# The 5x5 convolution of the queries moves wholly to TensorE, and an image's turn is cut at another place

## The chip, the cores and the metric

The kernel runs on one core of one Trainium2 chip. The metric is the device time of one execution in microseconds (us); lower is better. Of the kernel before there are three timed executions, and one more that the hardware profiler recorded. The names of the engines are those of the profile: PE is TensorE's matmuls (PEld its weight loads), DVE is VectorE, ACT is ScalarE, POOL is GpSimd, SP is the queue that issues the DMAs.

## What is computed

A block over 16 images of 128 channels and 32x32 pixels, in fp32. Each image goes through a convolutional part, then through an attention with relative positions and a mixture of experts over its 1024 tokens. Only the convolutional part is touched here:

```python
x = x + bn(dwconv(x, dw0_w, 1), dw0_bn)               # depthwise 3x3
x = ffn(x, ffn0_w1, ffn0_bn1, ffn0_w2, ffn0_bn2)
x = x + window_attn(x, ...)                           # windows of 7x7, padded to 5x5 windows
x = x + bn(dwconv(x, dw1_w, 1), dw1_bn)
x = ffn(x, ffn1_w1, ffn1_bn1, ffn1_w2, ffn1_bn2)

def cga(x, ...):                                      # inside window_attn, for each window
    f = bn(einsum('bhcxy,hoc->bhoxy', heads, qkv_w))  # queries, keys, values
    q, k, val = f[:, :, :KD], f[:, :, KD:2 * KD], f[:, :, 2 * KD:]
    q = bn(dwconv(q, qdw_w, 2), qdw_bn)               # depthwise 5x5 within the window
    attn = softmax(einsum('bhcn,bhcm->bhnm', q, k) * KD ** -0.5 + bias)
    out = einsum('bhdm,bhnm->bhdn', val, attn)
    return pw(relu(out), proj_w, proj_bn)
```

## The kernel before

The program has five phases, one after the other, each closed by a barrier of all engines. The first, `conv_phase`, is the convolutional part. It takes the first 1122.7 us of the profiled span, and the change lies in it alone.

Inside it the images go one after the other through a software pipeline. Each engine runs the same turn for image n, as `turn(n)`: turns 0, 14 and 15 are written out, turns 1 to 13 are one loop. An engine runs its instructions strictly in the order in which its `turn` names them; semaphores couple the engines. No planner is at work: what PE does in a turn is the order of the calls in its `turn`, and the tiles of PSUM go round in that same order. There are four tiles of two banks each (`tile[0..3]`), each use (an "item") takes the next one, and PE may fill a tile only when its item of four places before has been read out (`tile_used`). The items are named by their work:

- Q, K0, K1: queries and keys, products of the image in windows (`xw`) with `w_qk`;
- C0 to C3: the part of the 5x5 convolution that PE does; 4, 4, 4 and 1 of the 13 slots, a slot being two windows, one in the upper and one in the lower channels;
- G: the group mean for the normalization of image n + 2;
- S0 to S3: scores; V0, V1: values; T0 to T3: transposes of the softmax weights; A0, A1: weights times values; P0, P1: projection;
- F0a, b, c and F1a, b, c: the two feed-forward nets (a and b fill two halves of `hidden`, c reads both).

In the turn of image n PE goes through Q K0 K1 C0-C3 of image n, G of n + 2, S V of n, F0 of n + 1, T A P of n, F1 of n - 1. F0's result `branch` is copied by ACT into `x2` and then cut into windows, `xw`, from which the next turn's Q reads (`into_windows`).

The 5x5 convolution of the queries is shared. ACT writes the normalized queries into `qp`, with a border of zeros, 11 numbers a row. DVE does 14 of the 25 taps, each one instruction over 128 x 819 numbers (`convolve` with `qconv_chain`, lines 1651 and 1653). PE does 11 taps as products with diagonal 128x128 matrices (`tap_products`, line 1862) of the shifted view of `qp`. DVE then adds PE's sums to its own (line 1732), and the scores can begin.

SP issues the DMAs in order. A turn of SP is: the load of `x` of image n + 3, once the group normalization of image n + 2 has read the buffer; the store of image n - 1; the load of `xo`, the image that the last net adds; and nine writes of an empty region (`pad`) of 520 KB each, which later phases need.

Of the kernel before, what the change touches and what calls it, by code (L numbers as in the profile page):

```python
# [1267 lines left out]
QTAPS_PE = 11  # L1268
EPS = 1e-5
BN = ("dw0", "ffn0_in0", "ffn0_in1", "ffn0_out", "q", "k_first", "k_second", "value", "qdw", "proj",  # L1270
# [4 lines left out]
def conv_phase(nc, NB, x_dram, y_dram, bn_dram, taps_dram, qtaps_dram, ffn_in_dram, ffn_out_dram, qk_dram, v_dram,  # L1275
# [9 lines left out]
    with ExitStack() as ctx:  # L1285
# [3 lines left out]
        def sem(name):  # L1289
# [6 lines left out]
        taps, qtaps = sb("taps", [P, 2, 9]), sb("qtaps", [P, 25])  # L1296
# [11 lines left out]
        x2 = sb("x2", [P, NW * WS, NW * WS])  # L1308
        xw = sb("xw", [P, WINDOWS, WIN])
        qp = sb("qp", [P, SLOTS * PITCH + 4, WS + 4])  # L1310
        tap_products = sb("tap_products", [P, QTAPS_PE, P])
# [15 lines left out]
        zero = [xp[:], x2[:], x3[:], qp[:], q[:, SLOTS * QROW:], keys[0][:], keys[1][:], values[:], prob[:], gshift[:, 1:2]]  # L1327
# [21 lines left out]
        qconv_chain = Chain(sem("qconv_step"), 25 - QTAPS_PE)  # L1349
# [4 lines left out]
        first_items = ["G", "G1", "F0a", "F0b", "F0c"]  # L1354
        F0, F1 = ["F0a", "F0b", "F0c"], ["F1a", "F1b", "F1c"]
        main_items = (["Q", "K0", "K1"] + [f"C{j}" for j in range(4)] + ["G"] + [f"S{j}" for j in range(4)] + ["V0", "V1"]
                      + F0 + [f"T{j}" for j in range(4)] + ["A0", "A1", "P0", "P1"] + F1)
        FIRST = len(first_items)
# [11 lines left out]
        def items_of(n):  # L1370

            left_out = (F1 if is_first(n) else []) + (F0 if is_last(n) else []) + ([] if has_after_next(n) else ["G"])
            return [m for m in main_items if m not in left_out]

        def place(n, item):

            if n is None:
                at, whole = first_items.index(item), 0
            elif is_last(n):
                at, whole = FIRST + sum(len(items_of(m)) for m in range(n)) + items_of(n).index(item), 0  # L1380
            else:
                skipped = 0 if is_first(n) else len(F1)
                at, whole = FIRST - skipped + items_of(n).index(item), len(main_items) // NT * n
            return at % NT, whole + at // NT

        LAST_F1 = FIRST + sum(len(items_of(m)) for m in range(NB))

        def last_place(item):
            at = LAST_F1 + F1.index(item)
            return at % NT, at // NT  # L1390
# [33 lines left out]
        def prepared(n, item):  # L1424

            if item == "G" and isinstance(n, int) and n < 2:
                return place(None, ("G", "G1")[n])
            return place(None, item) if is_first(n) else place(n - (2 if item == "G" else 1), item)

        def last_ffn(n, item):  # L1430

            return last_place(item) if is_last(n) else place(n + 1, item)

        @block.sync
        def _(sp):
# [8 lines left out]

            def store(n):
                used(sp, last_ffn(n, "F1c"))
                sp.dma_start(y_dram[n], y[:]).then_inc(stored, 16)

            def turn(n):
                if not (isinstance(n, int) and n >= NB - 3):  # L1450
                    sp.wait_ge(xp_ready, n + 3)
                    sp.dma_start(x[:], x_dram[n + 3]).then_inc(x_loaded, 16)
                if not is_first(n):
                    store(n - 1)
# [6 lines left out]

            turn(0)
# [35 lines left out]
        def _(act):  # L1498
# [9 lines left out]
            def into_windows(n):  # L1508

                used(act, prepared(n, "F0c"))  # L1510
                if not is_first(n):
                    act.wait_ge(x3_ready, n)
                act.activation(x2[:, 0:SIDE, 0:SIDE], image(branch), ACT.Copy).then_inc(x2_ready, 1)
                act.wait_ge(x2_ready, n + 1)
                for row in range(NW):
                    cut = x2[:, row * WS:(row + 1) * WS, :].rearrange("p r (w c) -> p w r c", w=NW)
                    ins = act.activation(xw[:, row * NW:(row + 1) * NW, :].rearrange("p w (r c) -> p w r c", r=WS), cut, ACT.Copy)
                ins.then_inc(xw_ready, 1)

            def ffn(where, number, out, parts="abc"):  # L1520

                for j, item in enumerate("abc"):
                    if item not in parts:
                        continue
                    at = where(f"F{number}{item}")
# [7 lines left out]
            def ffn0(n):  # L1533
                if not is_first(n):
                    act.wait_ge(x2_ready, n)
                ffn(lambda item: prepared(n, item), 0, branch)

            def ffn1(n, parts):
                if "c" in parts and not is_first(n):
                    act.wait_ge(stored, 16 * n)  # L1540
                ffn(lambda item: last_ffn(n, item), 1, y, parts)

            def turn(n):

                at = place(n, "Q")
                filled(act, at)

# [4 lines left out]

                for g in range(2):
# [8 lines left out]


                for v, slots in enumerate((slice(0, SLOTS_HALF), slice(SLOTS_HALF, SLOTS))):
# [3 lines left out]
                    for low in range(2):  # L1568
# [4 lines left out]
                    act.wait_ge(shifted, 2 * n + v + 1)  # L1573
                    act.activation(prob[:, slots, :, 0:WIN], score[:, slots, :].rearrange("p s (h m) -> p s h m", h=HEADS),
                                   ACT.Exp).then_inc(exps_ready, 1)
                if not is_last(n):
                    ffn0(n + 1)
# [16 lines left out]
                if not is_first(n):  # L1594
                    ffn1(n - 1, "ab")
                if not is_last(n):
                    into_windows(n + 1)
                if not is_first(n):
                    ffn1(n - 1, "c")
# [454 lines left out]
```

## Time and profile before

| | us |
|---|---|
| three executions | 4029.28, 4033.24, 4018.17 |
| median | 4029.28 |
| profiled execution | 4038.93 |
| its span | 4036.1 |
| convolutional phase in it | 0 to 1122.7 |

A row of the timeline is one run of equal instructions on an engine: its start, the time from its first start to its last end, the line, the operation, output and inputs, their shape and count, and in brackets how long the engine had stood idle before it and what ended that. An fp32 matmul stands in the trace as two records, so that 44 matmuls are x88.

### The profile page before, as it was taken

The page shows a single profiled execution, that of the slowest core. Times are in us where ns is not written, and L with a number is a line of the kernel's source. Part 1 is how long each engine was busy: PE and PEld are TensorE (multiplying, and loading weights), DVE is VectorE, ACT ScalarE, POOL GpSimd, SP SyncE. Part 2 cuts the span into 40 slices and gives each one's busy share as a digit, 9 for nine tenths or more (in the row PEclk, how much of TensorE's full clock was granted, in tenths as well). Part 3 has the DMA queues.
Part 4 walks back from the last instruction along what each step waited for, and adds up shares of the span by engine and source line. Part 5 has one row for each costly group of instructions (what it writes and reads, how often), then busy time and mean ns, then how long its engine had stood idle before and what let it go on. Part 6 is the DMA issues. An engine that isn't in the chain of part 4 may idle for free. (4 is left out here: it accounts for less than half of the span.)

```text
span 4036.1 us, 74325 instructions
## 1 busy us (share of the span) xinstructions
PE 3284.0 (81%) x26644; PEld 2560.8 (63%) x26644; DVE 2924.7 (72%) x5398; ACT 2212.4 (55%) x3456; POOL 737.9 (18%) x869
## 2 busy tenths in 40 slices
PE   5889898888756568888888888888888886699993
PEld 3566565656445446767766776776767675587872
DVE  7898989998634357767777777787777775577763
ACT  2545545554334346656666666666656663477770
POOL 1000000000000100122122121122121122466660
PEclk9999999999877779988898888899889997899995
DMA  1223131322347599999999999999999994577768
GB/s 50 92 75 121 68 121 68 126 83 97 117 144 290 215 314 363 353 319 342 338 348 344 327 345 334 334 371 332 341 324 332 357 335 150 189 243 238 237 203 333
DMA packets 278691, 980.15 MB, mean 243 GB/s; under 512 B 47524, under 2 KB 53424, under 8 KB 269286
## 3 DMA queue, kind: packets, MB, share of 16 engines
q1 hardware_dynamic: 261094, 942.17, 65.5%
q0 software_dynamic: 17280, 33.87, 2.3%
q8 instruction: 185, 3.03, 0.3%
q14 instruction: 132, 1.08, 0.1%
HBM read 486.23 MB, written 489.85 MB: 242 GB/s over the span
## 5 line engine op out<-in xcount | busy, mean ns | idle before, releaser
L1094 DVE CUSTOM_DVE_ANT_0 att_skewed<-att_score_ps,att_skewed 128x1024 f32<-128x1024 f32 x512 | 625.4, 1222 | 271.7 <-issue 254.2
L956 ACT ACTIVATE att_skewed<-att_skewed,att_neg_max 128x1024 f32<-128x1024 f32 x512 | 588.8, 1150 | 350.8 <-DVE att_neg_max L1094 350.0
L1212 PE MATMUL att_turn_ps<-att_ident,att_skewed 128*128 128x128 f32 x4096 | 594.6, 292 | 110.1 <-ACT att_skewed L956 107.8
L947 ACT ACTIVATE att_rows<-att_wide_ps 128x1152 f32<-128x1152 f32 x512 | 574.1, 1121 | 184.1 <-PE att_wide_ps L1176 182.8
L1212 PEld LDWEIGHTS att_turn_ps<-att_ident,att_skewed 128*128 128x128 f32 x4096 | 497.9, 150 | 278.3 <-ACT att_skewed L956 239.9
L1102 DVE COPY att_turned<-att_turn_ps 128x1024 f32<-128x1024 f32 x512 | 625.2, 1221 | 30.8 <-PE att_turn_ps L1212 30.2
L1176 PE MATMUL att_wide_ps<-att_ps,att_qs 98*128 98x128 f32 (+3 forms) x1920 | 456.8, 361 | 52.6 <-issue 30.1
L1204 PE MATMUL att_score_ps<-att_ks,att_qs 96*128 96x512 f32 x1024 | 382.9, 457 | 21.2 <-DVE att_neg_max L1094 20.1
L1176 PEld LDWEIGHTS att_wide_ps<-att_ps,att_qs 98*128 98x128 f32 x1920 | 327.2, 210 | 108.4 <-issue 66.5
L911 POOL DMA_INDIRECT expert_rows<-att_expert_rows,att_place x256 | 247.1, 965 | 792.0 <-DVE att_place L1052 706.5
L152 POOL DMA_INDIRECT expert_parts<-exp_parts,exp_rows x284 | 300.1, 1057 | 195.2 <-ACT exp_parts L183 129.2
L1862 PE MATMUL conv_tile<-conv_qp,conv_tap_products 128*128 128x252 f32 (+1 forms) x1408 | 276.8, 356 | 0.0
L170 ACT ACTIVATE exp_hid<-exp_hid_ps,exp_weights 128x512 f32<-128x512 f32 x284 | 197.5, 696 | 132.4 <-PE exp_hid_ps L249 132.3
L1862 PEld LDWEIGHTS conv_tile<-conv_qp,conv_tap_products 128*128 128x128 f32 x1408 | 239.0, 189 | 36.9
L1222 PE MATMUL att_tail_ps<-att_turned,att_vals 128*32 128x128 f32 x8192 | 258.4, 280 | 1.3 <-DVE att_turned L1102 1.3
L1222 PEld LDWEIGHTS att_tail_ps<-att_turned,att_vals 128*32 128x32 f32 x8192 | 223.0, 112 | 25.9 <-issue 23.4
L1653 DVE SCALAR_TENSOR_TENSOR conv_q<-conv_qp,conv_qtaps,conv_q 128x819 f32<-128x819 f32 x208 | 223.0, 1072 | 7.3
L210 DVE CAST exp_hidh<-exp_hid 128x512 fp32r<-128x512 f32 x284 | 124.5, 438 | 134.4 <-ACT exp_hid L170 124.7
L1204 PEld LDWEIGHTS att_score_ps<-att_ks,att_qs 96*128 96x128 f32 x1024 | 169.7, 208 | 55.0 <-DVE att_neg_max L1094 42.6
L214 DVE TENSOR_TENSOR exp_hidl<-exp_hid,exp_hidh 128x512 fp32r<-128x512 f32 x284 | 194.0, 683 | 0.0
L1571 ACT ACTIVATE conv_values<-conv_tile 49x1024 f32<-49x1024 f32 (+1 forms) x64 | 53.2, 832 | 253.1 <-PE conv_tile L1887 252.4
L1808 PE MATMUL conv_tile<-conv_hidden,conv_w_out 128*128 128x512 f32 x256 | 129.3, 629 | 60.8 <-ACT conv_hidden L1504 60.8
(258 smaller groups left out, 5529.6 us busy)
## 6 DMA issues: line engine op xcount, KB each, us to landing
skewed_rows<-att_rows SPq DMA_DIRECT2D x512, 576.0 KB, 5.4
att_skewed<-skewed_rows SPq DMA_DIRECT2D x512, 512.0 KB, 7.1
expert_rows<-conv_pad SPq DMA_DIRECT2D x144, 520.0 KB, 7.0
exp_weights<-split_weights SPq DMA_DIRECT2D x71, 1028.0 KB, 6.8
att_qs<-queries SPq DMA_DIRECT2D x192, 128.0 KB
att_ks<-keys SPq DMA_DIRECT2D x192, 128.0 KB
exp_rows<-expert_rows SPq DMA_DIRECT2D x71, 260.0 KB, 2.8
sum_part<-expert_parts SPq DMA_DIRECT2D x32, 512.0 KB, 9.7
```

Of the source, the lines that this page charges most:

```text
L152: pool.indirect_dma_start(parts_dram, bass.IndirectOffsetOnAxis(ap=index, axis=0), parts[b % NY][:, t, :], None, bounds_check=bound, oob_i ...
L911: pool.indirect_dma_start(rows_dram, bass.IndirectOffsetOnAxis(ap=place[k][:, t:t + 1], axis=0), expert_rows[k][:, t, :], None).then_inc(s ...
L947: act.activation(rows[s % ROWS][:], wide_ps[:, 0:WIDE], ACT.Copy).then_inc(wide_read, 1)
L956: act.activation(skewed[r % RING][:], skewed[r % RING][:], ACT.Exp, bias=neg_max[:, k:k + 1], scale=-1.0, accum_out=sums[:, k:k + 1]).then ...
L1094: dve.tensor_tensor_reduce(skewed[r % RING][:], score_ps[:], skewed[r % RING][:], -SCALE, 3.0e38, ALU.add, ALU.min, neg_max[:, k:k + 1]).t ...
L1102: dve.tensor_copy(turned[r % (2 * HEADS)][:], turn_ps[:]).then_inc(turn_read, 1)
L1176: ins = pe.matmul(bank_of[:, a:b], left, right, start=(first[a // HALF] == j), stop=(last[a // HALF] == j), skip_group_check=True)
L1204: last = pe.matmul(score_ps[:, c:c + HALF], qs[b][0:STACK, h, i * P:(i + 1) * P], ks[b][:, h, c:c + HALF], start=True, stop=True)
L1212: last = pe.transpose(turn_ps[:, t * P:(t + 1) * P], skewed[r % RING][:, t * P:(t + 1) * P], ident[:])
L1222: last = pe.matmul(tail_ps[h * DH:(h + 1) * DH, 0:P], vals[b][:, t, h, :], turned[first + h][:, t * P:(t + 1) * P], start=(t == 0), stop=( ...
L1653: ins = dve.scalar_tensor_tensor(out, shifted_in, tap, out, ALU.mult, ALU.add)
L1862: last = pe.matmul(to[:, 0:(end - rows) * WS], tap_products[:, t, :], qp[:, rows + dy:end + dy, dx:dx + WS], start=(t == 0), stop=(t == QT ...
```

## The change

Four things are done, all in `conv_phase`.

1. DVE's 14 taps and its additions go. `qp` is copied by 16 DMAs a turn into `stacked`: four shifted copies (by 0, by a column, by a row, by both) of each quarter of 32 channels, so that for a quarter `a` the 128 partitions of `stacked[:, a]` hold the same 32 channels four times. A product with a 128x32 matrix then does four taps of 32 channels at once. 25 taps take nine such passes, for four quarters, into four groups of 32 columns of the array. That is 36 matmuls for an item C in place of 11. ACT takes the sum out of PSUM into `q` and adds the shift (`convolved`).
2. The turn is cut elsewhere. PE's turn of image n is now S V of n, Q of n + 1, G of n + 2, F1 of n - 1, T A P of n, K0 K1 C0-C3 of n + 1, F0 of n + 2. The other engines follow. What used to lie in turn 0 ahead of the scores goes into the prologue.
3. ACT cuts `branch` directly into windows (ten instructions in place of one copy and five), between V and the first exponential. The copy to `x2` comes late in the turn (`keep_branch`).
4. On DVE all score tiles are read before the softmax begins, and `last_convolution(n)` runs at the end of its own turn, undivided after `first_convolution(n + 2)` and `add_attention(n)`. `stacked` and `xw` are zeroed at the start by POOL.

```diff
+            def copies(n):                     # SP, in turn n - 1 right behind the load of x
+                used(sp, place(n, "Q"))
+                for k, offset in enumerate((0, 1, WS + 4, WS + 5)):
+                    for a in range(4):
+                        to = stacked[k * DH:(k + 1) * DH, a, :, :].rearrange("p r c -> p (r c)")
+                        of = flat(qp[a * DH:(a + 1) * DH, :, :])
+                        size = (SLOTS * PITCH + 4) * (WS + 4) - offset
+                        sp.dma_start(to[:, 0:size], of[:, offset:offset + size]).then_inc(copied, 16)
...
             def into_windows(n):               # ACT
-                act.activation(x2[:, 0:SIDE, 0:SIDE], image(branch), ACT.Copy).then_inc(x2_ready, 1)
...
+                    act.activation(xw[:, row * NW:row * NW + NW - 1, 0:k * WS]..., inside, ACT.Copy)
...
+                    ins = act.activation(border, lines[:, :, (NW - 1) * WS:], ACT.Copy)
...
             def turn(n):                       # ACT
+                (V0, V1)
+                    into_windows(n + 1)
+                exponentials(n, 0)
+                    queries(n + 1)
+                exponentials(n, 1)
+                    ffn1(n - 1)
+                (T, A, P)
+                    keys_of(n + 1)
+                    convolved(n + 1)
+                    keep_branch(n + 1)
+                    ffn0(n + 2)
...
             def turn(n):                       # DVE
-                convolve(qconv_chain, n, q[:, 0:SLOTS * QROW]..., qp, qtaps[:], 5, SLOTS * PITCH, WS, "qdw", None)
-                for j in range(4):
-                    dve.tensor_tensor(q[:, part], q[:, part], tile[at[0]][:, 0:part.stop - part.start], ALU.add)
...
+            def convolution(n):                # PE
+                pe.wait_ge(copied, 256 * n + 256)
+                for j in range(4):
+                    for t in range(PASSES):
+                        dy, dx = (2 * k for k in divmod(t, 3))
+                        for a in range(4):
+                            last = pe.matmul(to[a * DH:(a + 1) * DH, 0:(end - rows) * WS], tap_products[:, t, a, :],
+                                             stacked[:, a, rows + dy:end + dy, dx:dx + WS], start=(t == 0), stop=(t == PASSES - 1),
+                                             skip_group_check=True)
```

PE's rows before, at the end of V (L1887) in a turn, with the first half of F0 behind it (L1800) and the start of its second (L1808); the names are output and inputs:

```order
L1887 MATMUL conv_tile<-conv_w_v,conv_xw 49x64 x17
L1800 MATMUL conv_tile<-conv_x,conv_w_in 128x512 [waits conv_tile3_used,conv_x1_ready]
L1800 MATMUL conv_tile<-conv_x,conv_w_in 128x512
L1800 MATMUL conv_tile<-conv_x,conv_w_in 128x512 [waits conv_tile0_used]
L1800 MATMUL conv_tile<-conv_x,conv_w_in 128x512
L1808 MATMUL conv_tile<-conv_hidden,conv_w_out 128x512 [waits conv_tile0_used,conv_tile3_used,conv_tile1_used]
```

Nothing but tiles and a convolution of the turn before is waited for there.

The same place in the loop now, from V (L1915) on, with Q (L1852) and G (L1835):

```order
L1915 MATMUL conv_tile<-conv_w_v,conv_xw 49x64 x17
L1859 REGISTER_ALU
L1810 ISA [waits conv_xw_ready]
L1852 MATMUL conv_tile<-conv_xw,conv_w_qk 128x490 [waits conv_tile2_used]
L1852 MATMUL conv_tile<-conv_xw,conv_w_qk 128x147
L1852 MATMUL conv_tile<-conv_xw,conv_w_qk 128x490
L1852 MATMUL conv_tile<-conv_xw,conv_w_qk 128x98
L1810 ISA
L1834 REGISTER_ALU [waits conv_tile3_used]
L1835 MATMUL conv_tile<-conv_parts,conv_group 128x2 [waits conv_moments_ready]
```

Q of the next image has moved from the start of the turn to right behind V, and its wait for the windows with it; G and a whole net stand behind that wait.

SP's rows in the loop now (L1444 loads `x`, L1435 are the copies, L1439 the store):

```order
L1444 ISA [waits conv_xp_ready]
L1444 DMA conv_x<-in_x 128x1024
L1412 ISA
L1435 DMA conv_stacked<-conv_qp 32x1331 [waits conv_tile2_used]
L1435 DMA conv_stacked<-conv_qp 32x1331 x3
L1435 DMA conv_stacked<-conv_qp 32x1330 x4
L1435 DMA conv_stacked<-conv_qp 32x1320 x4
L1435 DMA conv_stacked<-conv_qp 32x1319 x4
```

The 16 copies stand behind the wait for the group normalization of image n + 2, and ahead of the store and the nine writes.

## Rows read from the trace of the kernel before

**Rows 1.** Busy time by engine over a stretch (us and instructions), clock, DMA share
```profile
500.00:600.00 100.00, 90.91 (x590) 63.25 (x590) 89.14 (x122) 48.66 (x73) 1.08 (x2) 0.98 0.33 122
```

**Rows 2.** Timeline of PE, from one F1 through a whole turn
```profile
568.94 1.98 PE L1808 MATMUL conv_tile<-conv_hidden,conv_w_out 128*128 128x512 f32 x4 [1.30 <-ACT conv_hidden L1504]
...
575.91 4.38 PE L1834 MATMUL conv_tile<-conv_xw,conv_w_qk 128*128 128x490 f32 x16
580.13 17.30 PE L1862 MATMUL conv_tile<-conv_qp,conv_tap_products 128*128 128x252 f32 x88
...
597.53 4.53 PE L1879 MATMUL conv_tile<-conv_keys,conv_q 128*64 128x196 f32 x52
601.89 2.96 PE L1887 MATMUL conv_tile<-conv_w_v,conv_xw 128*49 128x64 f32 x100
606.21 3.70 PE L1800 MATMUL conv_tile<-conv_x,conv_w_in 128*128 128x512 f32 x8 [1.36 <-DVE conv_score L1746]
612.46 1.96 PE L1808 MATMUL conv_tile<-conv_hidden,conv_w_out 128*128 128x512 f32 x4 [2.55 <-ACT conv_hidden L1504]
...
617.68 3.00 PE L1898 MATMUL conv_tile<-conv_ident,conv_prob 128*128 128x128 f32 x26
622.29 3.12 PE L1908 MATMUL conv_tile<-conv_probT,conv_values 128*64 128x49 f32 x100 [1.61 <-ACT conv_probT L1582]
626.43 2.30 PE L1917 MATMUL conv_tile<-conv_mixed,conv_w_proj 128*128 128x490 f32 x6 [1.01 <-ACT conv_mixed L1504]
628.56 3.60 PE L1800 MATMUL conv_tile<-conv_x,conv_w_in 128*128 128x512 f32 x8
```

**Rows 3.** Timeline of PE, the scores of turns 1, 14 and 15
```profile
143.00 4.53 PE L1879 MATMUL conv_tile<-conv_keys,conv_q 128*64 128x196 f32 x52
...
985.82 4.53 PE L1879 MATMUL conv_tile<-conv_keys,conv_q 128*64 128x196 f32 x52
...
1050.20 4.53 PE L1879 MATMUL conv_tile<-conv_keys,conv_q 128*64 128x196 f32 x52
```

**Rows 4.** Timeline of DVE, its taps and its additions in a turn
```profile
580.57 14.36 DVE L1653 SCALAR_TENSOR_TENSOR conv_q<-conv_qp,conv_qtaps,conv_q 128x819 f32<-128x819 f32 x13
595.05 1.07 DVE L1732 TENSOR_TENSOR conv_q<-conv_q,conv_tile 128x252 f32<-128x252 f32 x3
```

**Rows 5.** Timeline of PE in the attention phase, products into 32 columns
```profile
1708.93 1.95 PE L1222 MATMUL att_tail_ps<-att_turned,att_vals 128*32 128x128 f32 x64
```

**Rows 6.** Timeline of ACT, the windows and the values
```profile
570.05 1.68 ACT L1517 ACTIVATE conv_xw<-conv_x 128x245 f32<-128x245 f32 x5
...
603.90 2.05 ACT L1571 ACTIVATE conv_values<-conv_tile 49x1024 f32<-49x1024 f32 x2 [15.56 <-PE conv_tile L1887]
...
607.53 1.30 ACT L1571 ACTIVATE conv_values<-conv_tile 49x576 f32<-49x576 f32 x2
```

**Rows 7.** Timeline of PE and ACT in turn 0
```profile
53.36 6.17 PE L1834 MATMUL conv_tile<-conv_xw,conv_w_qk 128*128 128x490 f32 x16 [4.01 <-ACT conv_xw L1517]
...
56.77 1.16 ACT L1504 ACTIVATE conv_qp<-conv_tile,conv_shift,conv_scale 128x490 f32<-128x490 f32 x2 [3.46 <-PE conv_tile L1834]
...
79.14 5.85 PE L1879 MATMUL conv_tile<-conv_keys,conv_q 128*64 128x196 f32 x52
```

**Rows 8.** Of SP: one issue; then by line, and packets within 5 us
```profile
1.17 0.42 SPq L1439 DMA_DIRECT2D conv_group<-in_group  x1
...
conv_group<-in_group SPq DMA_DIRECT2D x1, 64.0 KB, 1.9
...
q1 hardware_dynamic: 539, 2.00, 100.3%
```

**Rows 9.** Timeline of POOL at the start, one zeroing
```profile
2.88 1.21 POOL L1479 MEMSET conv_qp<- 128x1331 f32 x1
```

**Rows 10.** Timeline at the phase's end: last convolution, next phase
```profile
1092.01 0.81 DVE L1651 TENSOR_SCALAR conv_x<-conv_x,conv_taps,conv_shift 128x1024 f32<-128x1024 f32 x1 [10.47 <-PE conv_tile L1810]
...
1122.74 0.33 SPq L421 DMA_DIRECT2D proj_ident<-in_ident  x1
```

More of the change, by code:

```diff
@@ L1524, in ffn @@
                         continue
-                    at = where(f"F{number}{item}")
+                    at = place(n, f"F{number}{item}")
                     filled(act, at)
@@ L1561, in turn, with convolved, exponentials @@
                                        last=(h == HEADS - 1 and s > 0))
[L1564 removed]
+            def convolved(n):
+                for j in range(4):
+                    at = place(n, f"C{j}")
+                    filled(act, at)
+                    part = slice(4 * j * QROW, min(4 * j + 4, SLOTS) * QROW)
+                    act.activation(q[:, part], tile[at[0]][:, 0:part.stop - part.start], ACT.Identity,
+                                   bias=col(shift, "qdw")).then_inc(tile_used[at[0]], 1)
+            def exponentials(n, v):
+                slots = (slice(0, SLOTS_HALF), slice(SLOTS_HALF, SLOTS))[v]
+                act.wait_ge(shifted, 2 * n + v + 1)
+                act.activation(prob[:, slots, :, 0:WIN], score[:, slots, :].rearrange("p s (h m) -> p s h m", h=HEADS),
+                               ACT.Exp).then_inc(exps_ready, 1)
+            def turn(n):
+                for v in range(2):
                     at = place(n, f"V{v}")
@@ L1793, in begin, with ffn @@
                 return tile[where[0]]
-            def ffn(where, number, source, carried):
+            def ffn(n, number, source, carried):
                 for j in range(2):
-                    at = where(f"F{number}{'ab'[j]}")
+                    at = place(n, f"F{number}{'ab'[j]}")
                     to = begin(at)
@@ L1859, in turn, with prologue @@
                     rows, end = 4 * j * PITCH, min(4 * j + 4, SLOTS) * PITCH
-                    for t in range(QTAPS_PE):
-                        dy, dx = divmod(25 - QTAPS_PE + t, 5)
-                        last = pe.matmul(to[:, 0:(end - rows) * WS], tap_products[:, t, :], qp[:, rows + dy:end + dy, dx:dx + WS],
-                                         start=(t == 0), stop=(t == QTAPS_PE - 1))
-                    last.then_inc(tile_filled[at[0]], 1)
-                if has_after_next(n):
-                    moments_mean(n + 2)
+                    for t in range(PASSES):
[4 more added lines that the diff above has]
+                                             skip_group_check=True)
+                    last.then_inc(tile_filled[at[0]], 1)
+            def prologue():
+                moments_mean(0)
+                moments_mean(1)
+                ffn0(0)
+                queries(0)
+                keys_of(0)
+                convolution(0)
+                ffn0(1)
+            def turn(n):
                 for g in range(2):
```

234 lines of the change are left out of this document (121 added, 113 removed).

## The prediction, made before the changed kernel was run

> **What bounds the kernel now.** I read the phase first, since the change lies in it. Over a stretch of the steady turns [rows 1] PE is busy 91% and DVE 89%, ACT half, the DMA engines a third: two engines are nearly full, so relieving one pays only as far as the other follows. Then the timeline of PE over one turn [rows 2]. PE's work, start to start, is S 4.36, V 2.96, F0 3.70 and 5.22, T 3.00, A 3.13, P 2.13, F1 3.60 and 6.97 (568.94 to 575.91), Q with K 4.22, C 17.14 (580.13 to 597.27), G 0.26: 56.7 us. Between them stand five stops of 1.36, 2.55, 1.61, 1.01 and 1.30 us, 7.8 together, none over 2.6. That makes 64.5 us; the mean of 14 turns is (1050.20 - 143.00)/14 = 64.80 [rows 3]. So the turn is PE's own chain, with ACT's read-outs in its stops. DVE is a second chain of nearly the same length: 13 taps are 14.36 us, the first tap 1.1, three additions 1.07 and one more 0.2 [rows 4], 16.8 us in all.
>
> **The change in a steady turn.** DVE loses those 16.8 us, but since PE's chain is as long, this alone gives nothing; DVE will stand idle some 18 us a turn, waiting for the scores and for P.
>
> *C on PE.* Removed: 17.14 us. Added: 144 matmuls into groups of 32 columns, 288 records, 216 of 252 numbers and 72 of 63. The nearest row is the attention's product into 32 columns [rows 5]: 64 records in 1.95 us, the last one some 0.27 long, so 26.7 ns from start to start at 128 numbers. The nets' records of 512 numbers are 6.97/16 us apart [rows 2], 0.85 ns a number, which would be 109 ns for 128: so four groups do run side by side, each at full rate. At 252 numbers that is 52.6 ns, 216 x 52.6 = 11.3 us; the 72 short ones at 26.7 or less, 1.9 us. C is 13.3 us, 3.8 less. From the other side, the scores go into two groups of 64 columns at 4.36/52 = 84 ns for 196 numbers [rows 2]; if no more than two ran side by side, a record were 108 ns and C 26 us, 9 more than before. Below 13.3 four groups cannot go. I take 13.3: the row has the same group width and order, only its input is contiguous, where this one reads 7 numbers of every 11.
>
> *The new wait.* Q of the next image stands behind V and waits for the windows. ACT gets V0 0.2 us after its end, which is 1.07 before V's end (64 of 100 records of 2.96 us), and reads out V for 2.05 + 1.30 us [rows 6]: 2.5 us past V's end. Then come ten window instructions. Five of 245 numbers took 1.68 [rows 6], so five of 196 take some 1.4 and five of 28 some 0.8 more. PE stands 4.7 us. Behind that wait are G, F1 and all that follows, and on DVE the softmax, since the read-out of G stands ahead of its sums. Bounds: 4.2 if the border copies cost next to nothing, 5.8 if each of the ten costs 0.33. Two stops shrink: the 1.36 ahead of F0 goes (F1 follows G at once), and the 2.55 in F0, when ACT was busy with the exponentials, becomes 1.30 like F1's.
>
> *The clock.* After a stop of 4.01 us in turn 0 the sixteen records of Q and K took 6.17 us in place of 4.38 [rows 7, 2]: TensorE then ran for a while at 1.2 GHz, and the price was 1.8 us. In the steady turns, where no stop is over 2.6, the mean shows only 64.80 - 64.52 = 0.3 of this. A stop of 4.7 in every turn should bring it in every turn: +1.8. Bounds: 0, if the work around counts for more than the stop, and 2.7.
>
> *The copies.* 16 DMAs of 32 partitions and 5.3 KB each, 2.7 MB a turn. They begin once DVE has normalized image n + 2, some 25 us into the turn (S, softmax, its wait for G, 6.8 us of sums and products), and C is due at about 41. Issuing takes 0.42 to 0.47 us each [rows 8], 7.6 together. 539 packets of some 4 KB in 5 us on 16 engines are 148 ns each [rows 8]; a row of 5.3 KB is 0.2 us, two rows per engine and DMA 0.4, so the issue bounds: landed 9.6 us behind the first, with 1.9 us for the last [rows 8]. No transfer from SBUF to SBUF stands in the trace; if a packet took twice as long, it were 15.2. I take the middle, 12.4. Landed at 37.5 they are hidden in a steady turn; at 40.5 just so.
>
> Sum: 39.55 (PE's work without C) + 13.3 + stops 1.61 + 1.01 + 1.30 + 1.30 + 4.7 + clock 1.8 = 64.6 us, with 0.1 for the handovers 64.7. Against 64.80 the 13 turns 1 to 13 give -1 us.
>
> **Ends of the phase.** *Start.* POOL zeroes 12,400 numbers a partition in place of 8,300, at 1.21 us for 1331 [rows 9]: +3.7, and the folding of the constants waits for it; with wider tables +4.4. Q of image 0 was out of PSUM at 57.93 [rows 7], now at 62.3. In place of going on with C at once, PE waits for the copies: 12.4, then C 13.3, and 1.7 for a clock that fell in ten idle us; then F0 of image 1, 3.70 + 1.30 + 5.22, now in the prologue. The first scores start at 99.9 instead of 79.14: +20.8. *Turn 0* was 63.9. It has no F1, and so the copies are not covered: 25 + 12.4 + 13.3 + 1.7 + 10.2 = 62.6: -1.3. *Turn 14* has no F0: 64.7 - 10.2 = 54.5 against 64.4 [rows 3]: -9.9. *Tail.* From the last scores to the next phase it was 72.5 us [rows 3, 10]. Now S and V 7.3; F1 of image 14, 3.6 + 4.3 (ACT is at V and the exponentials first) + 7.0 + 2.3 for the clock; T, A, P with their stops 10.9; ACT's read-out 2.1; attention added 1.9; from the last convolution on as before 30.7 [rows 10]: 70.1, -2.4.
>
> Total: -1 + 20.8 - 1.3 - 9.9 - 2.4 = +6.2 us. The profiled execution, 4038.93 (span 4036.1), would become 4045; it lies 9.7 over the median of the runs, so the median goes from 4029.3 to 4035. A measurement of this kernel can tell about 0.5% from no change, 20 us; this is no change.
>
> **Rivals.**
> *A, the copies are late.* If packets between 32 partitions cost twice (15.2 us to land) the start and turn 0 lose 2.8 each and 13 turns some 0.5: +18 in all, 4047. If they cost four times (26 us of transfer), every turn waits 14 us for C: it decides from about 16 us on, since C is due at 41, and ends far slower, +200. For it speaks that source and target have only 32 partitions; against it, that the DMA engines stand idle two thirds of the time.
> The Trainium skill, "SBUF — State Buffer", section "Door 1: The DMA port swizzle", has 32 partitions reach 8 of 16 ports, with about 218 GB/s at most; 2.7 MB would then take 12.5 us and land 14 to 15 behind the first issue, the time of the doubled packet; no row here shows it.
> *B, the groups run less than four wide* on the strided input. Every 10% of C is 1.3 us a turn, 21 us in all, so it decides for slower from 7% on. At three-quarters, C is 17.7 and the kernel is at 4029 + 6 + 70 = 4105; two wide, 4248. Against it: [rows 5], and that the old product read the same strides at full rate (at 0.85 ns a number 66 records of 252 are 14.1 of the 17.14 us, which leaves 0.14 for each short one).
> The Trainium skill, "TensorE: Matmul & The Clock Gate", section "Part 3: Packing small matmuls", measured 2.38 for three groups, 0.79 of ideal; by that C were 16.8 and the sum +60. The trace's 26.7 ns are all of four, so I go by the trace.
> *C, the clock holds* through the new stop. Then 1.8 goes from 14 turns and 5 from the ends: 6 - 30 = -24 or a little more, 4000 to 4005: faster. For it: stops of 2.5 close to one of 1.4 mostly don't bring the clock down now. Against: [rows 7].
> *D, the change does not do what it says*, in that PE never was the bound and DVE's 16.8 us were: then a turn falls by more than 4 us, to 4029 - 60. The stops in [rows 2] end with ACT, and only one with DVE (1.36), which speaks against it.
>
> **How the numbers follow.** Forecast as summed, 0.43 (4020 to 4049). A doubled 0.20, half of it past 4049; A fourfold 0.03; B 0.12; C 0.17; D 0.05. Faster by over 0.5% (under 4009): C and D, 0.22. Slower by over 0.5% (over 4049): half of A, B, and the upper edge of the forecast, 0.31. The rest, 0.47, within. The range 3992 to 4085 leaves out D, A fourfold and most of B. The likeliest case's own range is 4015 to 4050.
>
> **What would show it.** In the timeline of the changed kernel: C as 288 records in 13 to 14 us; a stop of 4.2 to 5.8 us ahead of Q, ended by ACT's windows; Q with K's first half or the net behind it stretched to half speed in most turns, and the phase's clock under 0.97; C in the steady turns beginning right behind K, with the copies landed 10 to 15 us after their first issue; first scores at about 100; a turn of 64 to 65.5 us; DVE's share of the phase near 68%. I am wrong if C's records come farther apart than 60 ns, if C waits for `copied` in steady turns by more than 1 us, or if the clock stays up behind the stop.

## The result: 0.6% slower, inside the range and above its likeliest value

| | before | after |
|---|---|---|
| median of the executions | 4028.28 us (5 runs, 4018.17 to 4033.24) | 4053.06 us (5 runs, 4049.64 to 4059.15) |
| ratio, 95% interval | | 1.0062 (1.0044 to 1.0080) |
| profiled execution, its span | 4038.93, 4036.1 | 4049.64, 4047.8 |
| convolutional phase ends at | 1122.74 | 1153.68 |
| rest of the span | 2913.4 | 2894.1 |

The forecast was 4035, the range 3992 to 4085. The measured 4053 lies 3 us beyond the likeliest case's own range (4015 to 4050) and in the part called slower (over 4049), to which the prediction gave 0.31. The phase is the sharper measure, since the rest of the program, the same in both, took anything from 2894 to 2913 us in the twelve profiled executions of this study. The phase became 30.9 us longer where 6.2 were forecast. Some 2 us of a phase are chance: the start is the same in the change, e1, e4 and e9, and its first scores began at 102.4, 102.6, 100.7 and 102.2.

**One steady turn.** The timeline of PE in the changed kernel, from the scores of one image to those of the next; columns as in [rows 2]:

```profile
568.75 4.53 PE L1907 MATMUL conv_tile<-conv_keys,conv_q 128*64 128x196 f32 x52
...
580.61 4.50 PE L1852 MATMUL conv_tile<-conv_xw,conv_w_qk 128*128 128x490 f32 x8 [4.54 <-ACT conv_xw L1513]
...
585.24 4.19 PE L1818 MATMUL conv_tile<-conv_x,conv_w_in 128*128 128x512 f32 x8
590.81 1.96 PE L1826 MATMUL conv_tile<-conv_hidden,conv_w_out 128*128 128x512 f32 x4 [1.39 <-ACT conv_hidden L1500]
...
602.34 3.12 PE L1940 MATMUL conv_tile<-conv_probT,conv_values 128*64 128x49 f32 x100 [1.58 <-ACT conv_probT L1600]
606.47 2.30 PE L1949 MATMUL conv_tile<-conv_mixed,conv_w_proj 128*128 128x490 f32 x6 [1.01 <-ACT conv_mixed L1500]
608.60 2.26 PE L1852 MATMUL conv_tile<-conv_xw,conv_w_qk 128*128 128x490 f32 x8
611.65 13.38 PE L1880 MATMUL conv_tile<-conv_stacked,conv_tap_products 128*32 128x252 f32 x288 [0.79 <-DMA conv_stacked<-conv_qp]
624.96 3.70 PE L1818 MATMUL conv_tile<-conv_x,conv_w_in 128*128 128x512 f32 x8
...
635.37 4.53 PE L1907 MATMUL conv_tile<-conv_keys,conv_q 128*64 128x196 f32 x52
```

C is short, as forecast: 13.31 us here from its start to the next, up to 13.46 in others, against 17.14 in [rows 2]. The new stop ahead of Q is 4.54. Behind it Q takes 4.50 where the same eight records of K take 2.26, and F1's first half 4.19 in place of 3.60 [rows 2]: the clock is at its lower level (1.2 GHz) for a while. And there is a stop that the forecast had not: PE waits for the copies ahead of C. It stands in the turns from 0 to 12, in 1 to 12 with 0.6 to 1.8 us, 12.3 us together; in six of these twelve it is over 1 us, which the prediction had named as a sign of being wrong.

**Queue of the DMAs.** SP's timeline, the copies at the start, in turn 0 and in the same steady turn:

```profile
61.32 10.15 SPq L1435 DMA_DIRECT2D conv_stacked<-conv_qp  x16
...
127.72 11.56 SPq L1435 DMA_DIRECT2D conv_stacked<-conv_qp  x16
...
594.24 0.35 SPq L1444 DMA_DIRECT2D conv_x<-in_x  x1
594.74 10.31 SPq L1435 DMA_DIRECT2D conv_stacked<-conv_qp  x16
```

The copies begin 26 us into the turn, as forecast (some 25), but a copy is issued every 0.64 us (10.31 for 16), not every 0.47, and C could start 16.9 us behind the first, where 12.4 was forecast. The view of DMAs over 590 to 615 us gives traffic in slices of 0.6 us, and for each of the four shifts the median from issue to landing in us, the last column:

```profile
GB/s 0 0 0 0 0 0 0 0 98 98 315 378 384 187 222 179 230 179 230 179 230 178 237 245 194 211 186 228 186 211 186 208 206 406 420 420 423 419 419 406
...
conv_stacked<-conv_qp SPq DMA_DIRECT2D x4, 166.4 KB, 5.0
conv_stacked<-conv_qp SPq DMA_DIRECT2D x4, 166.2 KB, 5.6
conv_stacked<-conv_qp SPq DMA_DIRECT2D x4, 165.0 KB, 6.2
conv_stacked<-conv_qp SPq DMA_DIRECT2D x4, 164.9 KB, 7.0
```

While the copies run the engines move some 205 GB/s; the load of `x` ahead of them (315 to 384) and the writes of `pad` behind (420) move nearly twice that. The landing grows from 5.0 to 7.0 us from the first four to the last, so they are issued faster than they are carried.

Part of this is the load of `x`, half a megabyte, issued 0.5 us ahead of the copies. At the start and in turn 13, where no such load stands ahead, the copies are issued at the same pace but the first land after some 3 us and the last after 5.4, and C could start 15.1 us behind the first issue at the start, against 16.9 here. The Trainium skill, "SBUF — State Buffer", section "Door 1: The DMA port swizzle", has 32 partitions reach half of the ports, about 218 GB/s; the trace agrees in size (205); e2 below, with neighbours on different ranges of partitions, moved 227, so the order of the copies is part of it.

**Where the 30.9 us arise.** Starts of the scores at the phase's ends, the start of turn 0's pieces, and the next phase, in the timeline after:

```profile
18.23 1.19 PE L1805 MATMUL conv_tile<-conv_ident,conv_tap_products 128*128 128x128 f32 x4 [18.23 <-DVE conv_tap_products L1659]
...
76.41 15.62 PE L1880 MATMUL conv_tile<-conv_stacked,conv_tap_products 128*32 128x252 f32 x288 [13.90 <-DMA conv_stacked<-conv_qp]
...
102.37 4.53 PE L1907 MATMUL conv_tile<-conv_keys,conv_q 128*64 128x196 f32 x52
...
145.69 15.11 PE L1880 MATMUL conv_tile<-conv_stacked,conv_tap_products 128*32 128x252 f32 x288 [6.61 <-DMA conv_stacked<-conv_qp]
...
1030.91 4.53 PE L1907 MATMUL conv_tile<-conv_keys,conv_q 128*64 128x196 f32 x52
...
1084.99 4.53 PE L1907 MATMUL conv_tile<-conv_keys,conv_q 128*64 128x196 f32 x52
...
1153.68 0.34 SPq L421 DMA_DIRECT2D proj_ident<-in_ident  x1
```

The scores of turn 1 start at 171.14. Against [rows 3, 10]:

| | before | after | difference | forecast |
|---|---|---|---|---|
| start, to the first scores | 79.14 | 102.37 | +23.2 | +20.8 |
| turn 0 | 63.86 | 68.77 | +4.9 | -1.3 |
| turns 1 to 13 | 842.82 (64.83 each) | 859.77 (66.14 each) | +17.0 | -1 |
| turn 14 | 64.38 | 54.08 | -10.3 | -9.9 |
| tail | 72.54 | 68.69 | -3.9 | -2.4 |
| sum | | | +30.9 | +6.2 |

So two terms are off, turn 0 and the steady turns, by 24 of the 24.7 us.

### The profile page after: what moved, and what is told of

Its sections match the earlier page's. It is cut to its first block and busy times, and to the rows that moved or that the text cites. A ratio compares the mean times of both kernels' runs of the same rounds, so it can differ in the third digit from the quotient of the medians.

```text
span 4047.8 us, 80591 instructions
## 1 busy us (share of the span) xinstructions
PE 3236.8 (80%) x29844; PEld 2486.2 (61%) x29844; DVE 2668.9 (66%) x5114; ACT 2238.4 (55%) x3600; POOL 743.5 (18%) x869
## 5 line engine op out<-in xcount | busy, mean ns | idle before, releaser
L1880 PE MATMUL conv_tile<-conv_stacked,conv_tap_products 128*32 128x252 f32 (+1 forms) x4608 | 219.8, 350 | 32.8 <-DMA conv_stacked<-conv_qp 32.8
L1880 PEld LDWEIGHTS conv_tile<-conv_stacked,conv_tap_products 128*32 128x32 f32 x4608 | 165.8, 109 | 86.7 <-DMA conv_stacked<-conv_qp 35.1
L1762 DVE SCALAR_TENSOR_TENSOR conv_score<-conv_tile,conv_bias 128x392 f32<-128x392 f32 (+1 forms) x112 | 54.2, 531 | 221.1 <-PE conv_tile L1907 221.1
L1481 POOL TENSOR_TENSOR conv_grstd<-conv_gvar,conv_minus_half 128x1 f32<-128x1 f32 x16 | 8.7, 544 | 958.8 <-DVE conv_gvar L1710 958.8
L896 POOL TENSOR_TENSOR att_rstd<-att_var,att_minus_half 128x8 f32<-128x8 f32 x16 | 26.7, 1669 | 778.3 <-DVE att_var L1010 778.3
```

Source lines behind the costliest of these rows:

```text
L1880: last = pe.matmul(to[a * DH:(a + 1) * DH, 0:(end - rows) * WS], tap_products[:, t, a, :], stacked[:, a, rows + dy:end + dy, dx:dx + WS], ...
```

## The experiments

The theory after the result: the steady turn's 66.1 us are PE's chain; 1 us of it is the copies' lateness, 2 the clock that falls behind the stop ahead of Q, 4.5 that stop. Rivals: one of these only stands in for another wait; the extra comes from DVE; the copies cost by themselves, whatever their order. "Phase" is the end of the phase in the profiled execution, "turn" the mean of turns 1 to 13. Each ratio goes by executions of the kernel before from the same session (medians 4032 to 4033 for e1 to e11), so it is not the quotient of two medians of this table.

| | turn | phase | median, runs | ratio to before (95%) |
|---|---|---|---|---|
| before | 64.83 | 1122.74 | 4028.28, 5 | |
| after | 66.14 | 1153.68 | 4053.06, 5 | 1.0062 (1.0044 to 1.0080) |
| e1 copies first | 64.99 | 1130.45 | 4034.27, 10 | 1.0001 (0.9986 to 1.0017) |
| e2 copies rotated | 64.92 | 1134.59 | 4036.23, 10 | 1.0006 (0.9991 to 1.0022) |
| e3 no copies | 64.95 | 1113.33 | 4014.36, 10 | 0.9947 (0.9931 to 0.9962) |
| e4 stop filled | 64.34 | 1124.51 | 4033.70, 10 | 1.0005 (0.9989 to 1.0021) |
| e6 e1, e2 and e4 | 63.00 | 1098.32 | 4001.94, 4 | 0.9925 (0.9903 to 0.9947) |
| e7 turn reordered | 59.75 | 1046.45 | 3940.38, 5 | 0.9773 (0.9755 to 0.9792) |
| e8 e3 with six passes | 61.49 | 1057.34 | 3956.53, 4 | 0.9816 (0.9793 to 0.9839) |
| e9 e1, nine taps back | 65.01 | 1136.05 | 4035.28, 10 | 1.0006 (0.9995 to 1.0017) |
| e10 e7, less zeroed | 59.77 | 1042.45 | 3944.62, 4 | 0.9772 (0.9754 to 0.9791) |
| e11 e7, 14 taps back | 62.39 | 1089.25 | 3994.16, 4 | 0.9897 (0.9879 to 0.9914) |

**e1, the copies ahead of the load.**

```diff
             def turn(n):                       # SP
+                if not is_last(n):
+                    copies(n + 1)
                 if not (isinstance(n, int) and n >= NB - 3):
                     sp.wait_ge(xp_ready, n + 3)
                     sp.dma_start(x[:], x_dram[n + 3]).then_inc(x_loaded, 16)
-                if not is_last(n):
-                    copies(n + 1)
```

> SP issues the 16 copies ahead of its wait for the normalization of image n + 2 (and of the load of x), so they start some 2 to 4 us earlier in a turn. If the copies' lateness is what the extra time of a steady turn comes from (theory A): the stop of 0.95 us ahead of C in turns 2 to 13 goes, turn 0 and 1 lose their stops of 6.6 and 1.8 in part, and the phase ends 15 to 20 us earlier than with the change (1153.7 before this edit). If the lateness only takes the place of another wait (the score read-outs, or the clock), C's stop goes and the turn stays at 66.1 us; the phase moves by less than 5 us.

```profile
571.07 10.05 SPq L1435 DMA_DIRECT2D conv_stacked<-conv_qp  x16
...
594.93 13.52 PE L1880 MATMUL conv_tile<-conv_stacked,conv_tap_products 128*32 128x252 f32 x288
```
```profile
conv_stacked<-conv_qp SPq DMA_DIRECT2D x4, 166.4 KB, 3.1
...
conv_stacked<-conv_qp SPq DMA_DIRECT2D x4, 164.9 KB, 5.4
```

SP's and PE's rows: this turn's scores had begun at 554.00, so the copies now begin 17 us into it, not 26 (9 us earlier, more than the 2 to 4 expected), and C follows K without a stop in every turn (at the start, ahead of the first, it still waits 13.5). The turn falls by 1.15 us, turn 0 from 68.77 to 60.50, the phase by 23.2. Nothing else took the stop's place: theory A of the expectation holds. The last lines are the view of DMAs over 571 to 590 us: with the load of `x` behind them the copies land after 3.1 to 5.4 us in place of 5.0 to 7.0, at the same pace of issue. So some 2 us of the copies' lateness was the load ahead of them.

**e2, the order of the copies.**

```diff
-                for k, offset in enumerate((0, 1, WS + 4, WS + 5)):
+                for j in range(4):
                     for a in range(4):
+                        k = (a + j) % 4
+                        offset = (0, 1, WS + 4, WS + 5)[k]
```

> The same 16 copies in another order: four that follow each other read four different quarters of partitions and also write four different ones (in the change, four that follow each other write the same quarter). If the cost of a copy is a limit on the 32 partitions that it writes, with transfers of neighbours in the queue lying side by side, the issue spacing falls from 0.66 to 0.47 us, the last copy lands 10 to 12 us after the first issue in place of 16.9, C's stop goes, phase 20 us earlier. If each transfer costs by itself (per packet, or SBUF to SBUF as such), nothing changes: within 3 us.

```profile
583.85 10.33 SPq L1437 DMA_DIRECT2D conv_stacked<-conv_qp  x16
```
```profile
GB/s 0 0 0 0 0 0 33 98 216 338 376 196 212 195 263 229 212 245 254 212 212 263 229 187 272 220 221 238 231 293 361 419 421 422 412 413 419 413 406 399
...
...
L1437 SPq DMA_DIRECT2D conv_stacked<-conv_qp x4: 531/590/597, 583.8 to 585.7; - x4
DMA to landing us min/median/max: 4.8/5.0/5.2
...
L1437 SPq DMA_DIRECT2D conv_stacked<-conv_qp x5: 584/591/591, 591.1 to 593.6; - x5
DMA to landing us min/median/max: 5.8/5.9/6.0
```

The last lines are the copies by their place in the queue, the first four and the last five. The issue takes 10.33 us as before, and the traffic is some 227 GB/s. The landing still grows, but by half as much: from 5.0 to 5.9 us, where the same places went from 5.0 to 6.9. So with neighbours that read and write different quarters the transfers fall less behind the issue, 0.65 us each: C could start 15.8 us behind the first copy (599.68 in that turn). Both expectations were half right: the order counts, by 1.1 us, the issue spacing doesn't fall. In the steady turns that was enough (0.3 and 0.2 us of stop remain in two of them), in turn 0 it was not (5.46 of 6.61 us remain). The phase falls by 19.1. What sets the 0.65 was not tried.

**e3, no copies.** `copies(n)` and PE's wait for `copied` are left out; PE waits for Q's read-out instead.

> Leaves the copies out altogether (the convolution of the queries reads the zeros that stacked was set to); C waits for the read-out of Q in their place. This prices them as a whole. Theory: start 12 to 13 us earlier, turn 0 by 6.6, turns 1 to 13 by 1 each: 30 to 35 us in all, the phase near 1120. If instead the slower clock and the stop ahead of Q are what the change costs, the phase stays over 1140.

The first scores start at 86.45, turn 0 is 59.9, the turn 64.95; the phase falls by 40.4: 15.9 at the start, 8.9 in turn 0, 15.5 in the 13 turns. The copies as a whole cost 40 us, more than the 30 to 35 expected (the start, turn 0 and the steady turns each gave 2 to 3 us more) and more than the 30.9 that the phase had lost. The turn is the same as in e1 (64.99): once on time, the copies cost a steady turn nothing.

**e4, the stop filled.**

```diff
             def queries(n):                    # PE
-                pe.wait_ge(xw_ready, n + 1)
                 at = place(n, "Q")
+                to = begin(at)
+                if not is_first(n):
+                    for j in range(5):
+                        pe.matmul(to[:, 0:HALF], ident[:], w_in[:, 0:2, :]..., start=True, stop=True)
+                pe.wait_ge(xw_ready, n + 1)
```

> The stop ahead of Q (4.5 us) is filled with five products of 128x512 numbers (ten records, 4.3 us) into Q's tile, which Q then overwrites; the wait itself stays. If the clock falls because PE stands there, it stays up now: Q 2.26 us in place of 3.6 to 4.5, G 0.26 and F1's first half 3.6, so 1.8 to 2.9 us a turn less and the phase 25 to 38 us earlier. If the clock fell for another reason (the kind of the work in C or in V), Q stays stretched and the phase moves by less than 5 us.

```profile
433.82 4.56 PE L1863 MATMUL conv_tile<-conv_w_in,conv_ident 128*128 128x512 f32 x10
438.33 2.36 PE L1852 MATMUL conv_tile<-conv_xw,conv_w_qk 128*128 128x490 f32 x8
...
467.39 13.51 PE L1885 MATMUL conv_tile<-conv_stacked,conv_tap_products 128*32 128x252 f32 x288 [1.59 <-DMA conv_stacked<-conv_qp]
```

Q is 2.36 us in every turn, and the granted clock over 200 to 1000 us is 1.00 in place of 0.96. So the fall of the clock in these turns came from PE standing there. The turn falls by 1.8, but C now reaches the copies earlier and waits 1.1 to 1.7 us: part of the gain is given back.

**e6, e1, e2 and e4 together.**

> The three edits of e1, e2 and e4 together: copies ahead of the load, in rotated order, and the stop ahead of Q filled. In e4 the clock stayed up (Q 2.36 us in place of 4), but the copies then were later against C (stop 1.4 in place of 0.95), so that its turn is 64.34. If clock and copies are separate costs, C's stop is gone too: a turn of 63.0 (64.9 of e1 less 1.9), turn 0 about 59, the phase ends near 1103 and the kernel 20 to 30 us before e1. If one cover serves for both (the clock falls elsewhere, or SP waits for Q), the turn stays at 64.3.

```profile
537.25 4.53 PE L1914 MATMUL conv_tile<-conv_keys,conv_q 128*64 128x196 f32 x52
...
600.28 4.53 PE L1914 MATMUL conv_tile<-conv_keys,conv_q 128*64 128x196 f32 x52
```

63.0 us, as the theory had it, and no stop ahead of C: the two costs are separate. Against e1 (64.99, no stop ahead of C either) the clock alone is worth 1.99 us a turn.

**e7, another order of the turn.** This takes the stop itself away: the windows are cut while PE is at F1.

```diff
             def turn(n):                       # PE, behind V
-                    queries(n + 1)
                     moments_mean(n + 2)
                     ffn1(n - 1)
+                    queries(n + 1)
...                                             # behind P
+                    ffn0(n + 2)
                     keys_of(n + 1)
                     convolution(n + 1)
-                    ffn0(n + 2)
             def turn(n):                       # ACT, behind V
-                    into_windows(n + 1)
+                    ffn(n - 1, 1, y, "ab")
                 exponentials(n, 0)
-                    queries(n + 1)
+                    into_windows(n + 1)
                 exponentials(n, 1)
-                    ffn1(n - 1)
+                    ffn1(n - 1, "c")
+                    queries(n + 1)
             def prologue():                    # PE and ACT
                 queries(0)
+                ffn0(1)
                 keys_of(0)
                 convolution(0)
-                ffn0(1)
```

`main_items` follow, the copies are rotated, and `keep_branch` stands ahead of F0's last.

> PE's turn becomes S V, G, F1, Q, T A P, F0, K C (before: S V, Q, G, F1, T A P, K C, F0); ACT reads V, F1's first halves, first exponential, windows, second exponential, F1's last, Q; the copy to x2 comes ahead of F0's last; in the prologue F0 of image 1 stands ahead of K and C of image 0; copies rotated. The windows are then cut while PE is at F1. Theory (PE's chain with its stops is the turn, the stop ahead of Q and its clock are avoidable): no stop over 2.6 in a steady turn, clock at 0.98 or more, turn 39.55 + 13.3 + stops of 1.3 to 2, 1.6, 1.0, 1.3 and 0 to 1.5 ahead of F0 (the convolution of image n + 2 on DVE ends 33 us into the turn), 59.5 to 61 us; first scores near 93; phase near 1050, kernel near 3955. Rival: the stop only moves (T waits for the softmax, F0 for DVE's convolution, C for copies that now start at 23 us), turn 63 to 65, kernel 4010 to 4040.

```profile
571.22 4.53 PE L1914 MATMUL conv_tile<-conv_keys,conv_q 128*64 128x196 f32 x52 [0.36 <-ACT conv_q L1573]
...
578.71 3.68 PE L1825 MATMUL conv_tile<-conv_x,conv_w_in 128*128 128x512 f32 x8
583.69 1.98 PE L1833 MATMUL conv_tile<-conv_hidden,conv_w_out 128*128 128x512 f32 x4 [1.30 <-ACT conv_hidden L1503]
...
590.66 2.26 PE L1859 MATMUL conv_tile<-conv_xw,conv_w_qk 128*128 128x490 f32 x8
...
597.38 3.12 PE L1947 MATMUL conv_tile<-conv_probT,conv_values 128*64 128x49 f32 x100 [1.62 <-ACT conv_probT L1607]
601.51 2.30 PE L1956 MATMUL conv_tile<-conv_mixed,conv_w_proj 128*128 128x490 f32 x6 [1.01 <-ACT conv_mixed L1503]
604.72 3.70 PE L1825 MATMUL conv_tile<-conv_x,conv_w_in 128*128 128x512 f32 x8 [0.91 <-DVE conv_x L1687]
...
617.15 13.51 PE L1887 MATMUL conv_tile<-conv_stacked,conv_tap_products 128*32 128x252 f32 x288
```

No stop in a steady turn is over 1.62 us, the clock is 1.00, the turn 59.75: 5.1 less than before, 6.4 less than after. The first scores start at 93.80, the phase ends at 1046.45, 76.3 us ahead of the kernel before. This version beats both.

**e8, three passes less.** e3, with `range(6)` for the passes: taps are left out of the sum.

> No copies (as e3, phase 1113.3, turn 64.95), and six of the nine passes of C, so part of the sum is left out. If PE's own chain is the turn, C is 8.96 us in place of 13.44, and each turn, the start and nothing else become 4.5 us shorter: turn 60.5, phase near 1041. If ACT (its nine us of keys lie beside C, until 9 us after P) or DVE then is late, the turn falls by 2 us or less.

```profile
580.21 4.50 PE L1849 MATMUL conv_tile<-conv_xw,conv_w_qk 128*128 128x490 f32 x8 [4.53 <-ACT conv_xw L1510]
...
584.84 3.96 PE L1815 MATMUL conv_tile<-conv_x,conv_w_in 128*128 128x512 f32 x8
```

C is 9.2 us where it was 13.45, 4.2 less (4.5 expected), and the turn falls by 3.5, to 61.49 (60.5 expected); the phase ends at 1057.3, not near 1041. No other engine has become late: the stops are those of e3 within 0.01 us. The rest is the clock: Q is 4.50 in nearly every turn, where in e3 it was mostly 3.7 to 3.95, and F1's first half 3.96 in place of 3.68. PE's chain is the turn, and a shorter turn with the same stop pays more for the clock.

**e9, nine taps back on DVE.**

```diff
                 last_convolution(n)            # DVE
+                spare_chain.begin(dve, n)
+                for j in range(9):
+                    spare_chain.step(dve.scalar_tensor_tensor(spare[:], flat(xp[:])[:, j:j + 819], taps[...],
+                                                              flat(xp[:])[:, 0:819], ALU.mult, ALU.add))
+                spare_chain.end()
```

> e1 (copies first, turn 64.99) with nine more instructions of 128x819 on DVE behind the last convolution of each turn, of the kind of the 14 taps that the change took away, into a tensor of their own that nobody reads: 1.1 us each, 9.9 in all. If DVE was not what bounds the turn, its 11.4 idle us ahead of the scores take them and the turn stays within 0.5 us of 64.99; if DVE's relief is what the new turn lives on, it grows by several us.

```profile
606.81 9.92 DVE L1789 SCALAR_TENSOR_TENSOR conv_spare<-conv_xp,conv_taps 128x819 f32<-128x819 f32 x9
619.34 1.04 DVE L1764 SCALAR_TENSOR_TENSOR conv_score<-conv_tile,conv_bias 128x392 f32<-128x392 f32 x2
```

9.9 us more on DVE, and the turn is 65.01 against 64.99. In the change's own order these 9.9 of the 16.8 us that DVE was relieved of are worth nothing in a steady turn, as forecast; more than its 11.4 idle us was not put back there. In the tail, where nothing covers them, they cost 6.6 us (75.2 in place of 68.6), so that the phase ends 5.6 us later than in e1.

**e11, fourteen back, in the order of e7.** e7 with the same edit and `range(14)`.

> e7 with 14 instructions of 128x819 put back on DVE behind the last convolution, of the kind that the change took away, into a tensor that nobody reads; 15.4 us a turn. In e7 DVE's chain from its first score read-out to its last reduction is 47.8 us of a turn of 59.75, so 11.9 are idle. Theory (DVE bounds nothing in e7, but its relief is what lets the turn be that short): the chain becomes 63.3 and so does the turn, +3.5, 50 us in all. Rival (PE's chain alone counts, DVE's relief was worth nothing here either, as in e9): the turn stays under 60.3.

```profile
575.82 15.46 DVE L1796 SCALAR_TENSOR_TENSOR conv_spare<-conv_xp,conv_taps 128x819 f32<-128x819 f32 x14
...
593.69 3.18 DVE L1771 SCALAR_TENSOR_TENSOR conv_score<-conv_tile,conv_bias 128x392 f32<-128x392 f32 x7
```
```profile
594.77 3.00 PE L1929 MATMUL conv_tile<-conv_w_v,conv_xw 128*49 128x64 f32 x100 [2.13 <-DVE conv_score L1771]
```

The scores had begun at 588.11; DVE reads them 5.6 us later in place of 1.6, and V waits 2.1 us for a tile that DVE has not read. The mean turn is 62.39, +2.6, where 63.3 was expected. From turn 2 on most turns are 62.1; four are 63.7, and in these V, behind its stop of 2.1 us, takes 4.5 us in place of 2.9: there the clock fell too. So with PE's turn at 59.75 these 15.5 us, nearly all of what DVE was relieved of, are worth 2.6 us a turn.

**e10, less zeroed.** In `zero`, `stacked[:, :, SLOTS * PITCH + 2:, :]` in place of `stacked[:]`.

> e7 with only the last two rows of each quarter of stacked zeroed (the copies write all the rest): POOL's one zeroing of 128x5324 numbers took 4.54 us in the trace of the change and stood ahead of the folding of the constants. If POOL's zeroing is what made the start later, everything from the first product on comes 4 to 4.5 us earlier: first product at 14 in place of 18, first scores at 89.5 in place of 93.8, phase 4 us shorter. If DVE's wider tables or the loads are what it waits for, 1 us or less.

```profile
2.89 0.17 POOL L1478 MEMSET conv_stacked<- 128x88 f32 x1
...
7.95 2.73 DVE L1640 MEMSET conv_values<- 128x3200 f32 x1 [0.61 <-issue]
...
10.85 3.25 POOL L1480 TENSOR_TENSOR conv_root<-conv_root,conv_minus_half 128x18 f32<-128x18 f32 x1 [2.78 <-DVE conv_root L1643]
...
16.54 1.19 PE L1812 MATMUL conv_tile<-conv_ident,conv_tap_products 128*128 128x128 f32 x4 [16.54 <-DVE conv_tap_products L1666]
```

POOL is done 4.4 us earlier and then waits 2.8 for DVE, whose own zeroing ends at 10.6: the first product moves from 18.23 to 16.54 only, 1.7 us where over 4 were expected. The expectation missed the second chain. The first scores still start 3.4 us earlier (90.43) and the phase ends 4.0 earlier, which looks like the forecast but is in good part chance: the other 1.7 us of the start come mostly from the first halves of F0, 5.34 and 5.10 us in place of 6.74 and 6.17, with the clock at its lower level for less of them. The whole time can't be told from that of e7.

## Why the prediction came out as it did

*The bound* (PE's own chain with its stops, DVE beside it): right. e9 adds 9.9 us to DVE for nothing in a steady turn, e8 takes time from C and the turn follows. Rival D is out. Among the signs, DVE's share of the phase, "near 68%", doesn't follow from the prediction's own terms: the 957 us that DVE was busy in the phase before, less 16 times 16.8, are 61% of the forecast phase, and 61% came (703 of 1153.7 us).

*C, 13.3 us*: right, 13.44. Four groups of 32 columns ran side by side on the strided input as in [rows 5]; rival B is out. By the estimate from the Trainium skill's figure ("TensorE: Matmul & The Clock Gate", section "Part 3: Packing small matmuls": 2.38 for three groups) C were 16.8 us; this trace doesn't agree.

*The new wait, 4.7 us*: right, 4.53. The stop of 1.36 us ahead of F0 went, and that of 2.55 became 1.39 (forecast 1.30).

*The clock, 1.8 us a turn*: right in kind, a little small. Filled (e6 against e1), the stop is worth 1.99. Rival C, that the clock holds, is out: it fell in every turn.

*The copies, landed 12.4 us behind the first issue*: this is the step that failed. It was 15.1 at the start, just inside the upper bound of 15.2, but 16.9 in the steady turns and 18.0 in turn 0, beyond it. Two numbers in it were too small, and a third was put at nothing. The issue was taken as 0.42 to 0.47 us each, from DMAs at the program's start; the copies took 0.63 to 0.72. And the transfer was taken from loads out of HBM, at 148 ns a packet; between 32 and 32 partitions the engines moved half as much. And the load of `x`, which stands right ahead of the copies in each of these turns, delayed their landing by some 2 us (e1); at the start, where there is none, the 15.1 are what a doubled packet gives. Rival A, with its doubled packet, described the transfer, but not the load; its +18 was nearer to the whole time's +25 than the forecast. With that step corrected (16.9 and 18.0) the sum would have had 0.94 us in each of 13 turns, 5.6 in turn 0 and 2.7 at the start, 20.5 in all: 26.7, and with 0.2 more for the clock and 0.14 for C in 13 turns 31.1, against the phase's 30.9 (what is left, +1.4 in the steady turns and +0.6 in turn 0 against -0.3 at the start, -0.4 in turn 14 and -1.5 in the tail, cancels). In turn 0 the 25 us to the copies were right (25.35), so its miss is nearly all the copies'.

*Start, turn 14 and tail*: +20.8, -9.9 and -2.4 were forecast, +23.2, -10.3 and -3.9 came. Of the start's miss 2.7 is the copies. The first product's +4.4 was +4.3 (13.94 to 18.23), though e10 shows that undoing the zeroing of `stacked` returns only 1.7 of it: DVE's own start is the second chain.

*From phase to kernel*: the forecast carried the profiled execution's 9.7 us over the median along. In fact before's rest of 2913.4 us was the longest of the twelve and after's 2894.1 the shortest, so that 30.9 in the phase stand beside 10.7 between the two profiled executions and 24.8 between the medians. What the phase took in the executions without a profile is not on record. That the medians miss the forecast difference of 6 by 19 us and the phase by 25 is therefore no credit to the forecast.

Where the expected gain went: C became 3.7 us shorter and stops of 1.36 and 1.2 went, 6.2 a turn; the stop ahead of Q took 4.5, the clock 2, the copies 0.9: +1.2, against the 1.3 measured. The turn's new cut was bought to cover the copies, and its price was the bare stop behind V.

## What to carry to other kernels

When work goes from a full engine to the one that sets the turn, count first what its new input costs: here a chain of 16 DMAs that needs 15 to 18 us from first issue to use, placed by the wait in front of it in its queue and delayed by the load in front of it. A wait of ACT's that stands bare on PE costs its length and then the clock; look for work of PE's that is ready and can go in front of it (F1 here) before shortening anything else. An engine's relief can be worth nothing now and 2.6 us a turn after the next edit.

## What the runs showed of the hardware that was not expected

- DMAs from 32 partitions to 32 partitions moved 205 GB/s when neighbours in the queue wrote the same quarter, 227 when they wrote different ones, beside 420 for writes of 128 partitions to HBM. Their issue took 0.63 to 0.72 us each, against 0.42 for a small load [rows 8]. With a load of 512 KB issued 0.5 us ahead of them they landed after 5.0 to 7.0 us, without one after some 3 to 5.4 (e1, and turn 13 of the change).
- Where a stop of 4.5 us came in every turn, Q behind it took 3.6 to 4.5 us, drifting from turn to turn, and the shorter turn (e8) had it at 4.5 nearly always. Matmuls on unused data in that stop held the clock at 1.00 at no other cost (e6 against e1). A stop of 2.1 us between S and V, in each of the turns 2 to 13, was followed by slower matmuls in four of these twelve (e11).
